# A vision-transformer kernel: six experts' float32 products as three passes of rounded parts

## The chip, the cores and the metric

The kernel runs on all 8 NeuronCores of one Trainium2 chip. Each core takes 4 of the 32 images and works alone; no data goes between cores. The time is device microseconds of the slowest core. TensorE multiplies, VectorE and ScalarE empty its accumulators (PSUM) and do the elementwise work, GpSimd does small sums and broadcasts in SBUF, and SyncE (SP) issues most of the DMAs. In the profile these are PE (with PEld for its weight loads), DVE, ACT, POOL and SP.

## The reference, cut to what matters

```
h = patches(x) @ W_proj + b_proj;  h = [cls_tok, h]                    # 65 tokens of 192 an image
h = h + attention(layernorm(h))                                        # 12 heads of 64, causal
x2 = layernorm(h)
scores  = sigmoid(x2 @ gate_weight.T);  s = scores + gate_bias         # 8 experts, 4 groups of 2
groups  = the best 2 groups by the sum of their two s;  idx = the best 2 experts within them
w       = scores[idx] / (sum + 1e-6)
y       = sum over experts e of  w_e * (silu(x2 @ w1_e.T) * (x2 @ w3_e.T)) @ w2_e.T
z       = (silu(x2 @ sw1.T) * (x2 @ sw3.T)) @ sw2.T                    # shared expert
out     = h + y + z                                                    # float32
```

## The kernel before, in words

A core has 256 patch tokens in two tiles of 128 (t = 0 and 1) and one class token, which is the same for all images up to the last step, since a causal class token sees itself alone. It is computed once, as column 128 of x2 and of the hidden values: `TC` = 257 columns. `x2_a` holds the first 128 of the 192 features as rows, `x2_d` the other 64, twice, in rows 0 to 63 and again in 64 to 127. So a product with the rest of w1 can run in the upper half of the array beside the product with the rest of w3 in the lower half.

The feed-forward part handles nine experts, number 0 being the shared one. The table `FFN` lists its 8 steps n: step 0 takes experts 0 to 2 for tile 0 and the class token, step 1 experts 0 to 2 for tile 1, and steps 2 to 7 one expert each (3 to 8), all 257 columns, with the PSUM bank pair each uses (4, 2, 6, 0, 4, 2). For a step `hidden_a(n)` (L491) issues the products with 128 rows, `hidden_d(n)` (L506) the rests; ScalarE's `silu_of(n)` (L667) follows, then VectorE's `product(n)` (L853), which adds 1 to `f_prod` and frees the banks. TensorE's order is written out by hand (L586 to L614): all hidden_a of a batch, then all hidden_d of it.

The router: `gate_a` and `gate_d` (L476, L483) give three times 8 scores in bank 2, ScalarE takes the exponential (L715) and loads the table for silu, VectorE's `route` (L818) does 16 small steps, with product(0) issued in step 8 and product(1) in step 15. `gate_exp` says that bank 2 is free.

After the last batch `down(c, t)` (L517) multiplies the hidden values of expert c with w2, 18 products in turn over 8 banks, and VectorE adds each to `y_out` with its weight `g_w` (`add_down`, L859). Ahead of the last expert's two, TensorE does `class_down` (L528), one product with `ysum`.

GpSimd makes `ysum` by itself (L279 to L296): for the experts in three groups of three it multiplies w2 with the class token's hidden column and weight, and adds up. A group waits for `f_prod`: 1, then 5, then 8 products done, the first group for the router too. Earlier GpSimd raises the variances of the layer norms to the power -0.5 (L222), copies the class column into `cxb` (L273, L275) for gate_a(2) and gate_d(2), and sums up the class token's attention output (L256 to L268). Each of its steps waits for the one before.

A product of float32 operands is shown in the profile as two MATMUL records.

Of the kernel before, what the change touches and what calls it, by code (L numbers as in the profile page):

```python
# [5 lines left out]
F32 = mybir.dt.float32  # L6
# [14 lines left out]
def vit_tower(nc, first, second, rows, rows_b, w_qk, w_v, w_o, w_ffn, w_2, out):  # L21
# [25 lines left out]
    with ExitStack() as ctx:  # L47
# [9 lines left out]
        def bank(n):  # L57
# [18 lines left out]


# [20 lines left out]
        x2_a, x2_d = (sb(n, [P, TC]) for n in ("x2_a", "x2_d"))  # L98
        silu = sb("silu", [P, 3, HH * (P + 1)])
        hid = sb("hid", [P, NE, TC])  # L100
# [29 lines left out]
        d_qk = [sem(f"d_qk{n}") for n in range(2)]  # L130
        d_ffn = [sem(f"d_ffn{n}") for n in range(3)]
# [16 lines left out]
            "z_done", "z_act", "z_dve", "wo_done", "xn2_done", "x2_turned", "x2_act", "x2_dve", "cxb_done"))  # L148
        gate_done, gate_exp, gate_step = (sem(n) for n in ("gate_done", "gate_exp", "gate_step"))
# [10 lines left out]
            (c, 1, 0, TC, b) for c, b in ((3, 4), (4, 2), (5, 6), (6, 0), (7, 4), (8, 2))]  # L160
        NGS = 16

# [21 lines left out]
        @block.sync  # L184
        def _(sp):
            for n in range(3):
                sp.dma_start(pix0[:, 2 * n:2 * n + 2, :], first[n]).then_inc(d_pix0[n], 16)
            for n in range(2):
                sp.dma_start(pix1[:, 3 * n:3 * n + 3, :], second[n]).then_inc(d_pix1[n], 16)

            sp.dma_start(wqk[:, 0, :], w_qk[0]).then_inc(d_qk[0], 16)
            sp.wait_ge(d_pix0[1], 16)
            sp.dma_start(wqk[:, 1, :], w_qk[1]).then_inc(d_qk[1], 16)
# [12 lines left out]
            sp.dma_start(out[IMG:IMG + P, :], y_out[:, 0, :]).then_inc(stored, 16)  # L206
            sp.wait_ge(y_added, NT * NE)
            sp.dma_start(out[IMG + P:IMG + 2 * P, :], y_out[:, 1, :]).then_inc(stored, 16)
            sp.wait_ge(stored, 48)

        @block.gpsimd
        def _(pool):
# [30 lines left out]
            pool.wait_ge(d_qk[0], 16)  # L243
# [24 lines left out]
            nc.gpsimd.tensor_tensor(osum[0:1, 0], osum[0:1, 0], bo_row[:], ALU.add).then_inc(osum_done, 1)  # L268
            inverse_deviation(c_mv[:, 1, 1:2], c_step, 9)
# [5 lines left out]
            nc.gpsimd.tensor_copy(cxb[:, 1, :], x2_d[:, CLS:CLS + 1].to_broadcast([P, P])).then_inc(cxb_done, 1)  # L275

# [22 lines left out]
        def _(pe):  # L299
# [183 lines left out]
            def gate_d(g):  # L483
                d = x2_d[0:DR, tile_columns(g)] if g < 2 else cxb[0:DR, 1, :]
# [132 lines left out]
        def _(act):  # L617
# [95 lines left out]
            nc.scalar.copy(x2_a[:, P + 1:TC], bank(4)[:, 0:P]).then_inc(x2_act, 1)  # L713
            act.wait_ge(gate_done, 1)
# [7 lines left out]
        def _(dve):  # L722
# [191 lines left out]
            keep_x2_d(1)  # L914
            dve.wait_ge(consts, 3)
# [89 lines left out]
```

## Time and profile before

| what | value |
|---|---|
| time, median of 3 runs | 65.81 us (65.39 to 65.88) |
| profiled execution's own time | 65.45 us |
| its spans, fastest and slowest core | 62.5 and 63.7 us |
| busy on core 1: PE, PEld, DVE, ACT, POOL | 58.9, 46.5, 34.6, 21.3, 23.2 us |
| HBM read | 6.42 MB, all landed before half of the span |

The profile is one execution. All its times are microseconds from the span's start, on core 1, the slowest. "Busy" is the time in which an engine has an instruction in hand; a releaser, behind "<-", is the instruction whose end let the next one start. The execution's time holds 1.75 us that lie outside the span.

### The profile page before, as it was taken

Reading aid. Unit: us, or ns where it says so; the run is one execution under the profiler, and the core shown is the slowest. Engines: PE = TensorE matmul, PEld = TensorE weight load, DVE = VectorE, ACT = ScalarE, POOL = GpSimd, SP = SyncE. Lnnn points to the kernel's source line nnn. Section 1 sums busy time; section 2 is a strip of 40 time slices with the busy share of each in tenths; the row PEclk is TensorE's granted clock in tenths of the full one; section 3 lists DMA queues with packets and bytes.
Section 4 is the critical chain, followed back from the end, with each engine's and each line's share of the span. In section 5 each row is a group of like instructions: output and inputs, shape, how many; then the busy total and the mean of one; then the engine's idle time right before and its main releaser. Section 6 shows DMA issues by size and latency. Waiting matters only on the chain.

```text
span 63.7 us, 1488 instructions; the slowest of 8 cores (62.5 to 63.7 us)
## 1 busy us (share of the span) xinstructions
PE 58.9 (93%) x573; PEld 46.5 (73%) x573; DVE 34.6 (54%) x111; ACT 21.3 (34%) x61; POOL 23.2 (36%) x54
## 2 busy tenths in 40 slices
PE   5999999799999999999999798999999999999920
PEld 1359667699879897564698796899867787899900
DVE  0044104854165568589765937310598900999950
ACT  0700002226595495839390401010860702400000
POOL 5437003060001999940003031500001599988200
PEclk9999999999999999999999999999999999999999
DMA  0597999999999852000000000000000000000003
GB/s 0 168 258 196 267 295 285 301 342 321 336 364 305 320 213 80 4 0 5 10 0 0 5 0 0 0 10 0 0 0 0 0 0 0 0 5 0 0 20 106
DMA packets 2187, 6.71 MB, mean 105 GB/s; under 512 B 250, under 2 KB 772, under 8 KB 2180
## 3 DMA queue, kind: packets, MB, share of 16 engines
q1 hardware_dynamic: 2168, 6.61, 33.4%
q8 instruction: 4, 0.07, 0.4%
q14 instruction: 3, 0.02, 0.1%
q10 hardware_dynamic: 12, 0.00, 0.0%
HBM read 6.42 MB, written 0.20 MB: 104 GB/s over the span
## 4 chain that ended last, share of the span: by engine, by line
PE 61%; DMA 13%; DVE 10%; issue 6%; SPq 3%; ACT 2%; DVEq 1%
DMA pix<-second 13%; PE pair L503 11%; PE pair L467 7%; PE pair L355 5%; PE pair L338 5%; PE pair L513 5%; PE pair L366 4%; PE pair L346 4%; DVE y_out L871 4%; PE pair L321 4%; DVE hid L857 3%; PE pair L373 3%; PE pair L450 2%; PE pair L421 2%; PE pair L308 2%
## 5 line engine op out<-in xcount | busy, mean ns | idle before, releaser
L503 PE MATMUL pair<-x_a,wffn 128*128 128x257 f32 (+2 forms) x48 | 9.2, 338 | 0.4 <-ACT x_a L711 0.3
L503 PEld LDWEIGHTS pair<-x_a,wffn 128*128 128x128 f32 x48 | 7.1, 190 | 1.8 <-DVE hid L857 0.8
L526 PE MATMUL pair<-w,hid 128*128 128x192 f32 x36 | 6.3, 329 | 0.0
L222 POOL TENSOR_TENSOR mv<-mv,power 128x1 f32<-128x1 f32 x4 | 2.2, 550 | 10.8 <-DVE mv L747 10.8
L526 PEld LDWEIGHTS pair<-w,hid 128*128 128x128 f32 x36 | 5.8, 190 | 0.3 <-issue 0.3
L302 PE MATMUL pair<-const-bfloat16-1.0 128*128 128x512 bf16 x13 | 5.0, 551 | 0.8 <-PEq L994 0.8
L308 PEld LDWEIGHTS pair<-pix 128*128 128x128 f32 x24 | 4.5, 213 | 1.6 <-DMA pix<-first 1.1
L308 PE MATMUL pair<-pix 128*128 128x192 f32 x24 | 5.3, 363 | 0.1
L513 PE MATMUL pair<-x_d,wffn 64*128 64x257 f32 (+2 forms) x48 | 5.4, 344 | 0.0
L871 DVE SCALAR_TENSOR_TENSOR y_out<-pair,g_w,y_out 128x192 f32<-128x192 f32 x16 | 5.4, 408 | 0.0
L857 DVE TENSOR_TENSOR hid<-pair,silu 128x257 f32<-128x257 f32 (+2 forms) x8 | 3.5, 454 | 3.1 <-ACT silu L672 3.0
L636 ACT ACTIVATE q<-pair,wqk 128x128 f32<-128x128 f32 x12 | 3.5, 365 | 4.6 <-PE pair L357 4.6
L672 ACT ACTIVATE silu<-pair 128x257 f32<-128x257 f32 (+2 forms) x8 | 3.2, 406 | 5.3 <-PE pair L513 5.1
L513 PEld LDWEIGHTS pair<-x_d,wffn 64*128 64x128 f32 x48 | 4.0, 186 | 0.9 <-issue 0.7
L467 PE MATMUL pair<-wo,z 128*128 128x192 f32 x24 | 4.3, 329 | 0.4 <-ACT z L663 0.4
L467 PEld LDWEIGHTS pair<-wo,z 128*128 128x128 f32 x24 | 3.8, 190 | 0.5 <-ACT z L663 0.5
L338 PE MATMUL pair<-x_a,wqk 128*128 128x128 f32 x24 | 3.6, 286 | 0.3 <-ACT x_a L620 0.3
L222 POOL TENSOR_TENSOR c_mv<-c_mv,power 4x1 f32<-4x1 f32 x2 | 1.1, 540 | 7.8 <-DVE c_mv L731 7.8
L355 PE MATMUL pair<-x_d,wqk 64*128 64x128 f32 x24 | 3.7, 289 | 0.0
L357 PE MATMUL pair<-xs_d,wqk 64*128 64x128 f32 x24 | 3.7, 289 | 0.0
L302 PEld LDWEIGHTS pair<-const-bfloat16-1.0 128*128 128x128 bf16 x13 | 1.5, 126 | 3.0 <-issue 2.7
L770 DVE TENSOR_REDUCE smax<-pair 128x6 f32<-128x390 f32 x4 | 2.2, 561 | 2.5 <-PE pair L421 2.5
(140 smaller groups left out, 109.9 us busy)
## 6 DMA issues: line engine op xcount, KB each, us to landing
wffn<-w_ffn SPq DMA_DIRECT2D x3, 576.0 KB, 11.7
wqk<-w_qk SPq DMA_DIRECT2D x2, 588.0 KB, 8.5
pix<-first SPq DMA_DIRECT2D x3, 320.0 KB, 5.3
w<-w SPq DMA_DIRECT2D x1, 864.0 KB, 14.0
wv<-w_v SPq DMA_DIRECT2D x1, 576.0 KB, 8.6
wo<-w_o SPq DMA_DIRECT2D x1, 576.0 KB, 9.6
pix<-second SPq DMA_DIRECT2D x2, 192.0 KB, 7.5
out<-y_out SPq DMA_DIRECT2D x2, 96.0 KB
```

Of the source, the lines that this page charges most:

```text
L302: pe.matmul(dst[:, 0:columns], warm, nc.const_aps.tensor(1.0, [P, columns], BF16), start=True, stop=True)
L308: mm = pe.matmul(bank(t)[:, 0:D], x, pix0[:, c, 0:D], start=(t == 0 and c == 0), stop=(c == KC - 1))
L338: pe.matmul(bank(b)[:, j * P:(j + 1) * P], wqk[:, half, j * P:(j + 1) * P], x_a[:, t, :], start=(j == 0), stop=False, skip_group_check=True)
L355: pe.matmul(bank(b)[:, j * P:(j + 1) * P], wqk[0:DR, half, c], x_d[:, t, :], start=False, stop=True, skip_group_check=True)
L357: mm = pe.matmul(bank(b + 1)[:, j * P:(j + 1) * P], wqk[DR:P, half, c], xs_d[DR:P, t, :], start=False, stop=True, skip_group_check=True)
L467: mm = pe.matmul(bank(2 + t)[:, 0:D], z[:, j, t, :], wo[:, j, :], start=(j == 0), stop=(j == HP - 1))
L503: pe.matmul(bank(b + m)[:, i * width:(i + 1) * width], wffn[:, g, w:w + P], x2_a[:, x0:x0 + width], start=(i == 0), stop=False, skip_group ...
L513: mm = pe.matmul(bank(b + m)[:, i * width:(i + 1) * width], wffn[rows, g, w:w + P], x2_d[rows, x0:x0 + width], start=False, stop=True, ski ...
L526: mm = pe.matmul(down_bank(c, t)[:, 0:D], hid[:, c, tile_columns(t)], w2[:, c, :], start=True, stop=True)
L636: ins = nc.scalar.activation(q[:, jj, t * P:(t + 1) * P], bank(4 + 2 * (n % 2))[:, j * P:(j + 1) * P], ACT.Identity, bias=bq[:, jj:jj + 1])
L857: nc.vector.tensor_tensor(hid[:, c0:c0 + count, x0:x0 + width], bank(b + 1)[:, 0:count * width].rearrange("p (e c) -> p e c", c=width), si ...
L871: ins = nc.vector.scalar_tensor_tensor(out=y_out[:, t, :], in0=src, scalar=g_w[:, t, c - 1:c], in1=y_out[:, t, :], op0=ALU.mult, op1=ALU.add)
```

## The change: what it does

1. **Rounded parts.** A float32r tile holds float32 numbers rounded to fewer mantissa bits. The weights of experts 3 to 8 are split into `w_hi` (rounded) and `w_lo` (the rounded remainder), x2 likewise into `xa_hi`, `xa_lo`, `xd_hi`, `xd_lo`. A float32 product of these steps becomes three float32r products: hi with hi, hi with lo, lo with hi. They have 258 columns, the last of them zero.
2. **Who splits.** GpSimd rounds and subtracts for experts 3 to 5, three slices of 384 columns, after the class token's attention sum and ahead of the layer norms' powers. For experts 6 to 8 ScalarE rounds, after its z copies, and VectorE subtracts, ahead of the router. For x2 ScalarE rounds ahead of the router's exponential, and GpSimd subtracts behind `cxb`.
3. **TensorE's order.** Batches are now steps 1, 2, 3 and 4, 5, 6, 7 (before: 1 alone, 2 to 4, 5 to 7). `gate_d(1)` comes right behind `gate_a(1)`, on all 128 rows (the gate's lower 64 weight rows are zero). The class token's two transposes go ahead of project(1).
4. **Loads.** The first half of `w_qk` is loaded in two pieces, 768 and 408 columns, with a semaphore each.

```diff
@@ sync
-            sp.dma_start(wqk[:, 0, :], w_qk[0]).then_inc(d_qk[0], 16)
+            sp.dma_start(wqk[:, 0, 0:2 * HF], w_qk0_a).then_inc(d_qk[0], 16)
+            sp.dma_start(wqk[:, 0, 2 * HF:], w_qk0_d).then_inc(d_qk0_d, 16)
...
@@ gpsimd, behind the attention sum
+            nc.gpsimd.memset(x2_a[:, TC:TC + 1], 0.0)
+            nc.gpsimd.memset(x2_d[:, TC:TC + 1], 0.0).then_inc(x2_pad, 1)
+            pool.wait_ge(d_ffn[1], 16)
+            for c in W_PARTS:
+                step(nc.gpsimd.tensor_copy(w_hi[:, 0, c], wffn[:, 1, c]))
+                ins = nc.gpsimd.tensor_tensor(w_lo[:, 0, c], wffn[:, 1, c], w_hi[:, 0, c].bitcast(F32), ALU.subtract)
+            ins.then_inc(w_split, 1)
...
@@ gpsimd, behind cxb
+            pool.wait_ge(x2_hi, 1)
+            nc.gpsimd.tensor_tensor(xa_lo[:], x2_a[:], xa_hi[:].bitcast(F32), ALU.subtract).then_inc(x2_lo, 1)
+            pool.wait_ge(x2_hi, 2)
+            nc.gpsimd.tensor_tensor(xd_lo[:], x2_d[:], xd_hi[:].bitcast(F32), ALU.subtract).then_inc(x2_lo, 1)
...
@@ gate_d
-                mm = pe.matmul(bank(2)[:, g * NR:(g + 1) * NR], d, gate_w[0:DR, 1, :], start=False, stop=True,
+                rows = P if g == 1 else DR
+                d = x2_d[0:rows, tile_columns(g)] if g < 2 else cxb[0:rows, 1, :]
+                mm = pe.matmul(bank(2)[:, g * NR:(g + 1) * NR], d, gate_w[0:rows, 1, :], start=False, stop=True,
...
@@ hidden_a
+                if n >= 2:
+                    g, e = divmod(c0, EG)
+                    pe.wait_ge(w_split, g)
+                    pe.wait_ge(x2_lo, 1)
+                    for m in range(2):
+                        w = slice((2 * e + m) * P, (2 * e + m + 1) * P)
+                        dst = bank(b + m)[:, 0:width]
+                        pe.matmul(dst, w_hi[:, g - 1, w], xa_hi[:], start=True, stop=False, skip_group_check=True)
+                        pe.matmul(dst, w_hi[:, g - 1, w], xa_lo[:], start=False, stop=False, skip_group_check=True)
+                        pe.matmul(dst, w_lo[:, g - 1, w], xa_hi[:], start=False, stop=False, skip_group_check=True)
+                    return
...
@@ hidden_d
+                    pe.wait_ge(x2_lo, 2)
+                    for wt, xt in ((w_hi, xd_hi), (w_hi, xd_lo), (w_lo, xd_hi)):
+                        for m in range(2):
+                            rows = slice(m * DR, (m + 1) * DR)
+                            mm = pe.matmul(bank(b + m)[:, 0:width], wt[rows, g - 1, w], xt[rows, :], start=False,
+                                           stop=(wt is w_lo), skip_group_check=True)
+                    mm.then_inc(f_done, 1)
...
@@ tensor, the order
             pe.wait_ge(x2_act, 2)
             gate_a(1)
-            hidden_a(1)
             pe.wait_ge(x2_dve, 2)
             gate_d(1)
-            hidden_d(1)
-            for n in (2, 3, 4):
+            for n in (1, 2, 3):
                 hidden_a(n)
-            for n in (2, 3, 4):
+            for n in (1, 2, 3):
                 hidden_d(n)
-            for n in (5, 6, 7):
+            for n in (4, 5, 6, 7):
                 hidden_a(n)
-            for n in (5, 6, 7):
+            for n in (4, 5, 6, 7):
                 hidden_d(n)
...
@@ scalar
+            act.wait_ge(d_ffn[2], 16)
+            for c in W_PARTS:
+                ins = nc.scalar.copy(w_hi[:, 1, c], wffn[:, 2, c])
+            ins.then_inc(w_hi_set, 1)
             act.wait_ge(x2_turned, 3)
...
+            nc.scalar.copy(xa_hi[:], x2_a[:]).then_inc(x2_hi, 1)
+            act.wait_ge(x2_dve, 2)
+            nc.scalar.copy(xd_hi[:], x2_d[:]).then_inc(x2_hi, 1)
             act.wait_ge(gate_done, 1)
...
@@ vector, ahead of route
+            dve.wait_ge(w_hi_set, 1)
+            dve.wait_ge(w_split, 1)
+            for c in W_PARTS:
+                ins = nc.vector.tensor_tensor(w_lo[:, 1, c], wffn[:, 2, c], w_hi[:, 1, c].bitcast(F32), ALU.subtract)
+            ins.then_inc(w_split, 1)
```

TensorE between the gate's first products and the second batch, before (`wffn` are the unsplit weights; L480 and L485 are the gate, L503 hidden_a, L513 hidden_d):

```order
L480 MATMUL pair<-wqk,x_a 128x8 [waits x2_act]
L503 MATMUL pair<-x_a,wffn 128x128 [waits d_ffn0]
...
L485 MATMUL pair<-wqk,x_d 128x8 [waits x2_dve]
L513 MATMUL pair<-x_d,wffn 128x128 x6
L503 MATMUL pair<-x_a,wffn 128x257 [waits d_ffn1]
...
L503 MATMUL pair<-x_a,wffn 128x257 [waits d_ffn1,gate_exp]
...
L503 MATMUL pair<-x_a,wffn 128x257 [waits d_ffn1,f_prod]
...
L513 MATMUL pair<-x_d,wffn 128x257 x6
L503 MATMUL pair<-x_a,wffn 128x257 [waits d_ffn2,f_prod]
```

The same place in the change (L501 and L508 are the gate, L537 and L558 float32 products, L528 to L530 the three passes, L549 those of a rest):

```order
L501 MATMUL pair<-wqk,x_a 128x8 [waits x2_act]
L508 MATMUL pair<-wqk,x_d 128x8 [waits x2_dve]
L537 MATMUL pair<-x_a,wffn 128x128 [waits d_ffn0]
...
L528 MATMUL pair<-xa_hi,w_hi 128x258 [waits x2_lo,w_split]
...
L528 MATMUL pair<-xa_hi,w_hi 128x258 [waits x2_lo,w_split,gate_exp]
...
L558 MATMUL pair<-x_d,wffn 128x128 x6
L549 MATMUL pair<-xd_hi,w_hi 128x258 [waits x2_lo]
...
L549 MATMUL pair<-xd_lo,w_hi 128x258 x2
L549 MATMUL pair<-xd_hi,w_lo 128x258 x2
...
L528 MATMUL pair<-xa_hi,w_hi 128x258 [waits x2_lo,w_split,f_prod]
```

The gate's last product (x_d) has moved ahead of step 1's products, and step 4, which was the third of its batch (the row that waits for d_ffn1 and f_prod), is now the first of the last batch.

GpSimd between the attention sum (L268, now L275) and the class sum, before:

```order
L268 TENSOR_TENSOR osum<-osum,bo_row 1x192 [waits pool_step]
L222 TENSOR_TENSOR c_mv<-c_mv,power 4x1 [waits c_step]
L222 TENSOR_TENSOR mv<-mv,power 128x1 [waits ln2_0]
L222 TENSOR_TENSOR mv<-mv,power 128x1 [waits ln2_1]
L273 COPY cxb<-x_a 128x128 [waits x2_act]
L275 COPY cxb<-x_d 128x128 [waits x2_dve]
L283 COPY hidc<-hid 128x1 [waits f_prod,d_w2]
```

and in the change:

```order
L281 CAST w_hi<-wffn 128x384 [waits d_ffn1]
L282 TENSOR_TENSOR w_lo<-wffn,w_hi 128x384 [waits pool_step]
...
L229 TENSOR_TENSOR c_mv<-c_mv,power 4x1 [waits c_step]
L229 TENSOR_TENSOR mv<-mv,power 128x1 [waits ln2_0]
...
L288 COPY cxb<-x_a 128x128 [waits x2_act]
L290 COPY cxb<-x_d 128x128 [waits x2_dve]
L292 TENSOR_TENSOR xa_lo<-x_a,xa_hi 128x258 [waits x2_hi]
L294 TENSOR_TENSOR xd_lo<-x_d,xd_hi 128x258 [waits x2_hi]
L302 COPY hidc<-hid 128x1 [waits f_prod,d_w2]
```

Casts and subtractions (three of each, the pattern shown once) stand ahead of the first power, two subtractions behind the copies into cxb.

## Rows read from the trace of the kernel before

**Rows 1.** The page's head, engines and granted clock

```profile
span 63.7 us, 1488 instructions; the slowest of 8 cores (62.5 to 63.7 us)
PE 58.9 (93%) x573; PEld 46.5 (73%) x573; DVE 34.6 (54%) x111; ACT 21.3 (34%) x61; POOL 23.2 (36%) x54
...
PEclk9999999999999999999999999999999999999999
```

**Rows 2.** The page's chain of waits, shares of the span

```profile
PE 61%; DMA 13%; DVE 10%; issue 6%; SPq 3%; ACT 2%; DVEq 1%
```

**Rows 3.** Windows, steps 2 to 7: length, each engine's busy time

```profile
core 1: us, PE busy (x) PEld busy (x) DVE busy (x) ACT busy (x) POOL busy (x), PEclk, DMA share, GB/s
...
50.12:52.91 2.79, 2.79 (x14) 2.19 (x12) 0.96 (x3) 0.45 (x2) 2.56 (x4) 1.00 0.00 0
...
sum 8.92, PE 8.86 PEld 6.46 DVE 5.46 ACT 3.63 POOL 4.47; mean PE 2.21 PEld 1.61 DVE 1.37 ACT 0.91 POOL 1.12
```

**Rows 4.** Line 503: a record's ns, least/median/most, first and last start, forms

```profile
L503 PE MATMUL pair<-x_a,wffn x48: 275/379/484, 39.1 to 52.6; 128*128 128x257 f32 x24, 128*128 128x129 f32 x12, 128*128 128x128 f32 x12
```

**Rows 5.** TensorE in order: start, length, line, names, [idle before <-releaser]

```profile
42.89 1.58 PE L503 MATMUL pair<-x_a,wffn 128*128 128x128 f32 x12
...
43.08 1.39 PE L503 MATMUL pair<-x_a,wffn 128*128 128x128 f32 x11
...
44.40 0.27 PE L485 MATMUL pair<-wqk,x_d 64*128 64x8 f32 x1
...
50.44 2.55 PE L503 MATMUL pair<-x_a,wffn 128*128 128x257 f32 x11
...
54.41 5.47 PE L526 MATMUL pair<-w,hid 128*128 128x192 f32 x32
59.72 0.49 PE L532 MATMUL pair<-ysum,ones 128*128 128x192 f32 x2
```

**Rows 6.** ScalarE in order

```profile
38.74 0.27 ACT L711 COPY x_a<-pair 128x129 f32<-128x129 f32 x1 [2.56 <-PE pair L585]
...
44.83 0.19 ACT L715 ACTIVATE g_t<-pair 128x24 f32<-128x24 f32 x1 [3.22 <-PE pair L485]
...
53.66 1.25 ACT L672 ACTIVATE silu<-pair 128x257 f32<-128x257 f32 x3 [3.05 <-PE pair L513]
```

**Rows 7.** VectorE in order

```profile
41.44 0.29 DVE L815 COPY x_d<-pair 128x128 f32<-128x128 f32 x1 [0.65 <-PE pair L321]
45.12 0.18 DVE L837 TENSOR_SCALAR g_sc<-g_t 128x24 f32<-128x24 f32 x1 [3.38 <-ACT g_t L715]
...
49.32 0.53 DVE L857 TENSOR_TENSOR hid<-pair,silu 128x384 f32<-128x384 f32 x1
...
49.97 1.10 DVE L857 TENSOR_TENSOR hid<-pair,silu 128x257 f32<-128x257 f32 x3
54.08 1.30 DVE L857 TENSOR_TENSOR hid<-pair,silu 128x257 f32<-128x257 f32 x3 [3.00 <-ACT silu L672]
...
60.63 0.72 DVE L871 SCALAR_TENSOR_TENSOR y_out<-pair,g_w,y_out 128x192 f32<-128x192 f32 x2
```

**Rows 8.** GpSimd in order

```profile
33.96 0.54 POOL L222 TENSOR_TENSOR c_mv<-c_mv,power 4x1 f32<-4x1 f32 x1 [6.15 <-DVE c_mv L731]
...
51.52 0.19 POOL L286 TENSOR_TENSOR hidc<-hid,g_w 128x3 f32<-128x3 f32 x1
...
53.01 1.40 POOL L290 TENSOR_TENSOR ysum<-ysum 128x576 f32<-128x576 f32 x1
...
58.70 0.59 POOL L296 TENSOR_TENSOR ysum<-ysum 128x192 f32<-128x192 f32 x1
```

**Rows 9.** Lines 783 and 258: least/median/most ns, first and last start

```profile
L783 DVE TENSOR_TENSOR pn<-s,rsum x4: 559/564/795, 20.7 to 30.4; 128x384 f32<-128x384 f32 x4
L258 POOL TENSOR_TENSOR osum<-wo,vcol x6: 502/503/821, 20.6 to 23.2; 128x192 f32<-128x192 f32 x6
```

**Rows 10.** Windows of core 5 at the end, columns as in rows 3

```profile
60.22:62.50 2.28, 0.00 (x1) 0.00 (x0) 0.50 (x2) 0.00 (x0) 0.00 (x0) 1.00 0.26 88
62.50:63.00 0.50, 0.00 (x0) 0.00 (x0) 0.00 (x0) 0.00 (x0) 0.00 (x0) 0.56 0.00 0
```

More of the change, by code:

```diff
@@ L18, with vit_tower @@
 SUM_EPS = 1e-06
-def vit_tower(nc, first, second, rows, rows_b, w_qk, w_v, w_o, w_ffn, w_2, out):
+def vit_tower(nc, first, second, rows, rows_b, w_qk0_a, w_qk0_d, w_qk1, w_v, w_o, w_ffn, w_2, out):
     D = out.shape[1]
@@ L75, in vit_tower @@
         w2 = sb("w2", [P, NE, D])
+        w_hi, w_lo = (sb(n, [P, 2, 3 * EG * P], F32R) for n in ("w_hi", "w_lo"))
+        xa_hi, xa_lo, xd_hi, xd_lo = (sb(n, [P, TC + 1], F32R) for n in ("xa_hi", "xa_lo", "xd_hi", "xd_lo"))
         bq, bk, bv = (wqk[:, 0, 3 * HF + n * HP:3 * HF + (n + 1) * HP] for n in range(3))
@@ L97, in vit_tower @@
         z = sb("z", [P, HP, NT, P])
-        x2_a, x2_d = (sb(n, [P, TC]) for n in ("x2_a", "x2_d"))
+        x2_a, x2_d = (sb(n, [P, TC + 1]) for n in ("x2_a", "x2_d"))
         silu = sb("silu", [P, 3, HH * (P + 1)])
-        hid = sb("hid", [P, NE, TC])
+        hid = sb("hid", [P, NE, TC + 1])
         stats1, stats2 = (sb(n, [P, NT, 6]) for n in ("stats1", "stats2"))
@@ L130, in vit_tower @@
         d_qk = [sem(f"d_qk{n}") for n in range(2)]
+        d_qk0_d = sem("d_qk0_d")
         d_ffn = [sem(f"d_ffn{n}") for n in range(3)]
@@ L148, in vit_tower @@
             "z_done", "z_act", "z_dve", "wo_done", "xn2_done", "x2_turned", "x2_act", "x2_dve", "cxb_done"))
+        w_split, w_hi_set, x2_hi, x2_lo, x2_pad = (sem(n) for n in ("w_split", "w_hi_set", "x2_hi", "x2_lo", "x2_pad"))
         gate_done, gate_exp, gate_step = (sem(n) for n in ("gate_done", "gate_exp", "gate_step"))
@@ L159, in vit_tower @@
         FFN = [(0, EG, 0, P + 1, 6), (0, EG, P + 1, P, 0)] + [
-            (c, 1, 0, TC, b) for c, b in ((3, 4), (4, 2), (5, 6), (6, 0), (7, 4), (8, 2))]
+            (c, 1, 0, TC + 1, b) for c, b in ((3, 4), (4, 2), (5, 6), (6, 0), (7, 4), (8, 2))]
         NGS = 16
+        W_PARTS = [slice(m * EG * P, (m + 1) * EG * P) for m in range(3)]
         Z_PARTS = [(0, slice(0, HP), 4), (1, slice(0, HH), 6), (1, slice(HH, HP), 4)]
@@ L242, in _ @@
             inverse_deviation(mv1[:, 1, 1:2], ln1[1], 3)
-            pool.wait_ge(d_qk[0], 16)
+            pool.wait_ge(d_qk0_d, 16)
             nc.gpsimd.tensor_copy(k[:, :, :, NQ], bk.unsqueeze(2).to_broadcast([P, HP, IMG])).then_inc(kcls_set, 1)
@@ L351, in queries_and_keys_d @@
                 b = 4 + 2 * (n % 2)
+                if n == 0:
+                    pe.wait_ge(d_qk0_d, 16)
                 pe.wait_ge(x1_act, 2 * t + 2)
@@ L507, in hidden_d @@
                 c0, count, x0, width, b = FFN[n]
+                if n >= 2:
+                    g, e = divmod(c0, EG)
+                    w = slice((2 * EG + e) * P, (2 * EG + e + 1) * P)
+                    pe.wait_ge(x2_lo, 2)
[5 more added lines that the diff above has]
+                    mm.then_inc(f_done, 1)
+                    return
                 for i in range(count):
@@ L580, in _ @@
             attend(1)
-            project(1)
-            turn_tile(0, xn2, xn2_done, 0, x2_turned)
+            pe.wait_ge(pt_kept, 4)
             pe.wait_ge(c_step, 11)
@@ L586, in _ @@
                              ).then_inc(x2_turned, 1)
+            project(1)
+            turn_tile(0, xn2, xn2_done, 0, x2_turned)
             pe.wait_ge(x2_act, 1)
@@ L713, in _ @@
             nc.scalar.copy(x2_a[:, P + 1:TC], bank(4)[:, 0:P]).then_inc(x2_act, 1)
+            act.wait_ge(x2_act, 2)
+            act.wait_ge(x2_pad, 1)
+            nc.scalar.copy(xa_hi[:], x2_a[:]).then_inc(x2_hi, 1)
+            act.wait_ge(x2_dve, 2)
+            nc.scalar.copy(xd_hi[:], x2_d[:]).then_inc(x2_hi, 1)
             act.wait_ge(gate_done, 1)
@@ L979 @@
                            np.broadcast_to(np.asarray(L0_ffn_gate_bias), (128, 8))], 1)
+    qk0 = np.concatenate([both(w_q[:, :half], w_k[:, :half]), b_heads], 1)
     arrays = {
@@ L984 @@
         "rows_b": np.stack([np.asarray(L0_tok_b_proj), np.asarray(L0_attn_b_O)]),
-        "w_qk": np.stack([np.concatenate([both(w_q[:, :half], w_k[:, :half]), b_heads], 1),
-                          np.concatenate([both(w_q[:, half:], w_k[:, half:]), gate], 1)]),
+        "w_qk0_a": qk0[:, :2 * half],
+        "w_qk0_d": qk0[:, 2 * half:],
+        "w_qk1": np.concatenate([both(w_q[:, half:], w_k[:, half:]), gate], 1),
         "w_v": both(w_v[:, :half], w_v[:, half:]),
```

3 lines of the change are left out of this document (1 added, 2 removed).

## The prediction, as it was made

> **What bounds the kernel now.** I read the page first. The span of the slowest core, core 1, is 63.7 us (the fastest has 62.5) and TensorE is busy for 93% of it, at full granted clock [rows 1]. The chain of waits says the same: 61% of it is matmul, VectorE has 10% [rows 2]. So fewer TensorE passes look like time won. But a share is an average, and the change touches one stage; so I went on to windows of that stage, then through each engine in order of time. Experts 3 to 8 take 8.92 us of TensorE [rows 3]. Within a batch the records of 257-column float32 products follow each other every (2.55 - 0.38)/10 = 0.217 us, those of 128-column products every (1.39 - 0.28)/10 = 0.111 us [rows 4, 5]. A float32 product is two records, each with its own weight load, so 0.111 us is also an upper bound of a weight load.
>
> Then the end. TensorE's 16 down products run from 54.41 on, VectorE adds them at its heels, and the class token's product starts at 59.72 [rows 5]. That product needs GpSimd's sum over the nine experts, whose last addition starts at 58.70 and takes 0.59 us: it ends at 59.29 [rows 8]. **GpSimd is off the chain by 0.43 us**, and that is the number to keep. Its chain comes to the middle three experts (3 to 5) at 51.52 [rows 8], and from there it is ten instructions, one behind the other, to 59.29: 7.77 us. The last three experts' products end at 55.4 [rows 7], before GpSimd comes to them.
>
> **The change part by part.**
>
> *The passes.* Every product with the first 128 rows of x becomes three rounded ones, 36 in all; the 64-row rests, which run two at a time in the two halves of the array, become 18 pairs. No row shows such a pass. Half of a 257-column record gives 0.108 us for one pass over 257 columns; that is the lower end. The upper end is a rounded pass that costs what a whole float32 record costs, 0.217. I take 0.112, as a record of two 128-column passes moves 256 columns in just this time. 54 slots of 0.112 are 6.05 us, against 36 of 0.217 = 7.8 before; the other 1.1 of the 8.92 are switches between full and half array (0.2 each: 2.79 less 12 x 0.217 in [rows 3]) and a wait on a product.
>
> *The order.* The gate of tile 1 (gate_d) moves from 44.40 to just ahead of hidden_a(1), at 42.89 [rows 5]: 1.5 us earlier. The exponential at 44.83 [rows 6] and the router at 45.12 [rows 7] follow, to 43.3 and 43.6. The router's product(1) starts 4.20 us behind its first instruction [rows 7]: now 47.8, done 48.3. TensorE: hidden_a(1) from 43.1 to 44.5; 12 slots, to 45.9; the rests of n = 1, 2, 3, to 47.5; hidden_a(4) to 48.4, where it meets product(1) nearly without a wait; hidden_a(5) to (7), 18 slots, to 50.4; then a switch and three slots, so that the rest of n = 4 is done at 51.2. From there to its product's end it takes 0.9 us: silu starts at 53.66 and the first product, of 0.43, at 54.08 [rows 6, 7]. So expert 5, now first of the **second** batch, is ready at 52.1; before it was third of the first, and ready at 49.97 + 1.10 = 51.07 [rows 7].
>
> *Who gains and who waits.* TensorE is ready for the down products at 52.1 rather than 54.41, VectorE is through with its products at 53.4 rather than 55.4, and 16 downs later TensorE stands at the class product at 57.5. But GpSimd needs expert 5 for its second group: 52.1 + 0.1 + 7.77 = 60.0. The class product, queued in front of the last expert's two downs, starts there, with a weight load that nothing has hidden. Before, the last addition started 1.24 us behind the class product (the second of the two at 60.63 [rows 7], at 60.96); with 0.1 for the cold start it now starts at 61.3. **That is 0.3 us later, though TensorE and VectorE come 2.0 us sooner.** No store moves with respect to it.
>
> *What else is added.* ScalarE: three casts of 384 columns before the copy at 38.74, ahead of which it idles 2.56 us [rows 6]; at 0.43 each, as its silu of 257 columns has 0.42, they are hidden, and with less than 1.3 us of cover they would delay x2. Two more of 258 columns, 0.4 each, end near 42.4: hidden. GpSimd: three casts and three subtractions of 384 columns in the 6.15 us of idleness before 33.96 [rows 8]. Between 0.59 for 192 and 1.40 for 576 columns [rows 8] a subtraction is 1.0 us, a cast between 0.5 and 1.0: 4.8 to 6.3 us in all. At the upper end VectorE's class normalisation and project(1) behind it slip by 0.1; I take 0. The class transposes ahead of project(1) are two short records in its wait for z; what they free at x2_a (0.3 us) is swallowed by gate_a(2), which waits for GpSimd's broadcast anyway. The split weight load is one more issue of 0.4 us in SP's queue, ahead of a wait that SP had; on core 1 the images land last, so I count 0, and up to 0.2 either way.
>
> *VectorE's three subtractions* of 384 columns (0.5 us each, as the like has 0.56 [rows 9], overlapped by some hundredths) stand ahead of the router, behind the copy that ends at 41.73 [rows 7]: until 43.2, 0.4 us before the router could start. This cover is thin, for GpSimd does its own two subtractions of 258 columns (0.73 us each, of which 0.57 in reading) from 42.1 on. The trace shows what happens when the two meet: a VectorE instruction with both inputs in SBUF took 0.795 instead of 0.56 us, and GpSimd's beside it 0.821 instead of 0.502 [rows 9]: each waited out the other. Lower bound: they miss each other, 0. Upper: VectorE waits for both, 2 x 0.57 less 0.4 of cover, 0.75. I take 0.2, one meeting, as nearest to [rows 9].
>
> **Sum:** 0.3 + 0.2 = +0.5 us, a span of 64.2. The profiled execution took 65.45 us; the median of the three runs shown is 65.81, so the forecast is 65.81 + 0.5 = **66.3 us**. The Trainium skill, page "SBUF — State Buffer", section "Who interferes with whom", has the two engines share one port as an exclusive lock, the second "fully blocks" until the first is done. [Rows 9] agree in kind. Taken strictly, with GpSimd first both times, the sum would be 0.3 + 0.75 and the time 66.9 us; with no lock at all 66.1.
>
> **Rivals.**
>
> 1. *VectorE is held up for longer* (slower). Both of GpSimd's subtractions fall in front of VectorE's second and third; the router starts at 44.1 to 44.3, product(1) ends at 48.8 to 49.0, hidden_a(5) waits and pays 0.1 for a cold start, and expert 5 slips by 0.4 to 0.9 more: 66.5 to 67.2 us. It decides once VectorE waits for over 0.4 us. For it: [rows 9], and GpSimd's even chance to come first. Two of VectorE's probabilities, at about 29 and 30, now meet GpSimd's splitting too. Against: of the two such instructions that ran beside GpSimd's work only one was held up [rows 9]. Chance 0.26.
> 2. *A rounded pass costs more than 0.112* (slower). 45 slots lie ahead of expert 5: at 0.16 each +2.2 us, at 0.217 +4.7, so 68.5 to 71. For it: nothing in the trace bounds the pass from above. Against: one pass over 258 columns can hardly need more than two over 128. Chance 0.08.
> 3. *The clock falls in the new gap* (slower). TensorE would stand idle from 57.6 to 60.0. On core 5 the granted clock fell between 62.50 and 63.00, the last matmul having ended at 60.22 [rows 10]: 2.3 to 2.8 us of idleness did it. Six records at half clock are 6 x 0.166 = 1.0 us at most: 67.3. Against: only a core whose clock falls early in the gap pays, and not every core is the slowest. Chance 0.06.
> 4. *GpSimd's chain does not bind* (faster): the class sum starts earlier than I place it. Then the end moves with VectorE, by up to 2.0 us: 63.8 to 65.1. For it: TensorE's and VectorE's work does shrink. Against: I find no earlier release of the second group than product(4), and 51.1 would be needed where I count 52.1. Chance 0.08.
>
> The forecast itself, a shift of 0 to 0.65 us with the gain lost at the class product, keeps 0.52.
>
> **Numbers.** A measurement of this kernel tells about 1%, 0.66 us, from no change. Slower by more: 0.25 of rival 1, 0.08, 0.05, and the forecast's tail of 0.05: 0.43. Faster: 0.07. Same: 0.50. The range, 65.5 to 67.3, takes in rivals 1 and 3 and the port's bounds (66.1 and 66.9), and leaves out rival 2 and rival 4.
>
> **What would show it.** Passes: 258-column rounded records 0.112 us apart. Order: exponential near 43.3, router between 43.6 and 44.1. Meetings: some of VectorE's three subtractions longer than 0.56 or GpSimd's two longer than 0.73. The heart: product(4) ending at 52.1 to 52.6, GpSimd's last addition ending at 60.0 to 60.5, and ahead of the class product an idle TensorE of over 2 us that GpSimd ends, VectorE idle beside it. Should the class product follow the downs without a gap, the forecast's mechanism is wrong; should GpSimd's last addition end before 59.3, the kernel is faster.

## The result, and the profile after

The changed kernel takes 66.87 us (median of 4 runs, 66.65 to 66.94), the kernel before beside it 65.84: a ratio of 1.017, 95% interval 1.012 to 1.022. Timed once more on another chip it was 66.89 to 65.51, ratio 1.022 (1.019 to 1.026). That is slower, by 1.0 to 1.4 us; the forecast was +0.5 us in a range that reached to 67.3. (All ratios, and both times of this second comparison and of its partner in experiment 6, leave out slow executions, in which one die had a lower clock or the time was over 1.5% above the fastest.) The profile is of the execution that took 66.65 us, against 65.45 before: 1.2 us more.

The cores come to their first query product at different times, 11.09 to 12.42 us in the two profiles compared here (10.98 to 14.44 in those of all kernels below), and so I count from its start ("rel" from here on; it stands at 12.42 on core 1 of before, 12.03 on core 6 and 11.77 on core 4 of after). So counted, the eight cores of each of the two kernels agree to a few hundredths up to the class product. In some of the kernels below single cores stand 0.2 to 1.4 us later than the rest; figures in rel times are those of the cores that agree. The page of the changed kernel shows core 0, whose span of 64.8 us is next to that of core 6, the longest (64.9): head, engines, clock and shares of the chain, to be held against [rows 1, 2].

```profile
span 64.8 us, 1560 instructions; the slowest of 8 cores (63.3 to 64.9 us)
PE 58.1 (90%) x597; PEld 47.7 (74%) x597; DVE 37.8 (58%) x114; ACT 23.2 (36%) x66; POOL 30.2 (47%) x64
...
PEclk9999999999999999999999999999999999999955
...
PE 65%; DVE 14%; POOL 12%; issue 3%; ACT 1%; POOLq 1%
```

GpSimd has entered the chain with 12%, and the clock row has ended below 9. TensorE in order on core 6; start, length, line and names (lines 528 to 530 are the passes of hidden_a, 549 those of hidden_d, 571 the down products, 577 the class product):

```profile
48.48 0.39 PE L528 MATMUL pair<-xa_hi,w_hi 128*128 128x258 f32 x1 [0.24 <-DVE hid L910]
...
48.94 0.28 PE L528 MATMUL pair<-xa_hi,w_hi 128*128 128x258 f32 x1
49.06 0.28 PE L529 MATMUL pair<-xa_lo,w_hi 128*128 128x258 f32 x1
49.18 0.28 PE L530 MATMUL pair<-xa_hi,w_lo 128*128 128x258 f32 x1
...
52.29 0.28 PE L549 MATMUL pair<-xd_hi,w_lo 64*128 64x258 f32 x2
52.52 5.46 PE L571 MATMUL pair<-w,hid 128*128 128x192 f32 x32
60.34 0.69 PE L577 MATMUL pair<-ysum,ones 128*128 128x192 f32 x2 [2.36 <-POOL ysum L315]
60.83 1.48 PE L571 MATMUL pair<-w,hid 128*128 128x192 f32 x4
```

TensorE is at the downs at 52.52, rel 40.49, where it was at rel 41.99 before [rows 5]: 1.5 us sooner. Then it stands idle for 2.36 us ahead of the class product, which starts at rel 48.31, where it was at rel 47.30 before. VectorE of the same core, from the subtractions (971) over the router's first step (890) to the products (910):

```profile
41.26 2.02 DVE L971 TENSOR_TENSOR w_lo<-wffn,w_hi 128x384 fp32r<-128x384 f32 x3
43.21 0.70 DVE L890 TENSOR_SCALAR g_sc<-g_t 128x24 f32<-128x24 f32 x1
...
47.90 0.53 DVE L910 TENSOR_TENSOR hid<-pair,silu 128x384 f32<-128x384 f32 x1
...
51.94 1.52 DVE L910 TENSOR_TENSOR hid<-pair,silu 128x258 f32<-128x258 f32 x4 [2.63 <-ACT silu L716]
```

And GpSimd: the subtractions for x2 (292, 294), then its sum from the middle experts (305) to its last addition (315):

```profile
41.81 1.06 POOL L292 TENSOR_TENSOR xa_lo<-x_a,xa_hi 128x258 fp32r<-128x258 f32 x1 [1.50 <-ACT xa_hi L764]
42.83 1.05 POOL L294 TENSOR_TENSOR xd_lo<-x_d,xd_hi 128x258 fp32r<-128x258 f32 x1
...
52.52 0.20 POOL L305 TENSOR_TENSOR hidc<-hid,g_w 128x3 f32<-128x3 f32 x1 [2.50 <-DVE hid L910]
...
59.70 0.59 POOL L315 TENSOR_TENSOR ysum<-ysum 128x192 f32<-128x192 f32 x1
```

GpSimd waits for expert 5's product, which ends at rel 40.34 (before: 38.66), and from 52.52 to 60.29 its ten instructions take the 7.77 us they took before [rows 8]. They start at rel 40.49, before at 39.10, as GpSimd was still busy with the first group then: 1.39 us later. Before, TensorE came 0.43 us after the sum; now it waits for it, so that 1.0 us is left. The place of the loss is the one predicted. Its size is not: the class product is 1.0 us late, and four of the eight cores also do their last records at half clock. The end of the span stands at rel 51.24 before, at rel 52.21 to 52.27 on the four cores that kept full clock, and at 52.48, 52.59, 52.83 and 53.08 on the others.

### The profile page after: what moved, and what is told of

Same layout as the page of the kernel before. It is cut to its first block, busy times and chain, and to the rows that moved or that the text cites. A ratio compares the mean times of both kernels' runs of the same rounds, so it can differ in the third digit from the quotient of the medians.

```text
span 64.8 us, 1560 instructions; the slowest of 8 cores (63.3 to 64.9 us)
## 1 busy us (share of the span) xinstructions
PE 58.1 (90%) x597; PEld 47.7 (74%) x597; DVE 37.8 (58%) x114; ACT 23.2 (36%) x66; POOL 30.2 (47%) x64
## 4 chain that ended last, share of the span: by engine, by line
PE 65%; DVE 14%; POOL 12%; issue 3%; ACT 1%; POOLq 1%
PE pair L321 8%; PE pair L327 7%; PE pair L488 6%; PE pair L376 5%; PE pair L357 5%; PE pair L387 4%; PE pair L365 4%; PE pair L340 4%; POOL ysum L306 4%; DVE w_lo L971 3%; PE pair L471 3%; PE pair L394 3%; POOL ysum L309 2%; PE pair L442 2%; DVE hid L910 2%
## 5 line engine op out<-in xcount | busy, mean ns | idle before, releaser
L716 ACT ACTIVATE silu<-pair 128x258 f32<-128x258 f32 (+2 forms) x8 | 3.0, 409 | 5.5 <-PE pair L549 3.8
L910 DVE TENSOR_TENSOR hid<-pair,silu 128x258 f32<-128x258 f32 (+2 forms) x8 | 3.4, 454 | 2.7 <-ACT silu L716 2.6
L528 PE MATMUL pair<-xa_hi,w_hi 128*128 128x258 f32 x12 | 3.7, 308 | 0.2 <-DVE hid L910 0.2
L686 ACT ACTIVATE k<-pair,wqk 128x128 f32<-128x128 f32 x12 | 3.6, 386 | 0.0
L306 POOL TENSOR_TENSOR ysum<-w,hidc 128x576 f32<-128x576 f32 x3 | 3.4, 1149 | 0.2
L357 PEld LDWEIGHTS pair<-x_a,wqk 128*128 128x128 f32 x24 | 3.0, 191 | 0.6 <-issue 0.6
L537 PE MATMUL pair<-x_a,wffn 128*128 128x129 f32 (+1 forms) x24 | 3.2, 283 | 0.2 <-ACT x_a L759 0.2
```

What stands on the lines that cost most here:

```text
L306: step(nc.gpsimd.tensor_tensor(ysum[:, c0:c1], w2[:, c0:c1], hidc[:, c0:c1].unsqueeze(2).to_broadcast([P, 3, D]), ALU.mult))
L357: pe.matmul(bank(b)[:, j * P:(j + 1) * P], wqk[:, half, j * P:(j + 1) * P], x_a[:, t, :], start=(j == 0), stop=False, skip_group_check=True)
L528: pe.matmul(dst, w_hi[:, g - 1, w], xa_hi[:], start=True, stop=False, skip_group_check=True)
L686: ins = nc.scalar.activation(k[:, jj, 2 * t:2 * t + 2, 0:NQ], bank(5 + 2 * (n % 2))[:, j * P:(j + 1) * P].rearrange("p (i c) -> p i c", c=NQ),
L910: nc.vector.tensor_tensor(hid[:, c0:c0 + count, x0:x0 + width], bank(b + 1)[:, 0:count * width].rearrange("p (e c) -> p e c", c=width), si ...
```

## The experiments

Each kernel is the change with one edit, unless it says otherwise. All ratios are to the kernel before, with 95% intervals. Experiment 1, the kernel with passes of 3, that of 4 in the change's order and the first timing of 6 ran on one chip (before 65.86 us); experiments 2 and 5, the float32 kernel of 3 and the mended order of 4 on a second (65.65); the last two timings of 6 on a third (65.51).

**1. The class product without GpSimd's sum.**

```diff
-                pe.wait_ge(ysum_done, 1)
                 pe.wait_ge(y_added, NT * 5 + 1)
-                pe.matmul(bank(0)[:, 0:D], ones[:], ysum[:, 0, :], start=True, stop=True).then_inc(yc_done, 1)
+                pe.matmul(bank(0)[:, 0:D], ones[:], osum[:, 0, :], start=True, stop=True).then_inc(yc_done, 1)
```

> The change, but the class token's product does not wait for GpSimd's class sum: it multiplies osum, which has long been there, so the class token's feed-forward part is left out of its row. GpSimd still does the whole sum, and nobody waits for it. Counted from a core's first query product, the change's class product starts at 48.3 us and ends the program at 52.25 where the clock did not fall. Theory (GpSimd's sum sets the end): class product at about 45.9, straight behind the downs, no fall of the clock among the last matmuls, end at 49.9, time 64.0 to 64.5, 2.4 to 2.9 below the change. Rival (the rounded passes or the new order cost the time on TensorE): end at 51.5 or later, time over 65.8. Rival (memory or store tail): the end stays near 52.2.

Measured: 64.28 us, ratio 0.974 (0.967 to 0.982). TensorE and GpSimd on core 4:

```profile
57.64 0.49 PE L576 MATMUL pair<-osum,ones 128*128 128x192 f32 x2
...
59.52 0.59 POOL L315 TENSOR_TENSOR ysum<-ysum 128x192 f32<-128x192 f32 x1
```

GpSimd ends as late as in the change, but nobody waits, and the end comes at rel 49.7, 2.5 us sooner. So everything that the change saves on TensorE and VectorE is there, and the one wait for GpSimd's sum takes all of it and 1.0 us more.

**2. Who pays for it: the order alone.** The kernel *before* with the new order of TensorE, float32 throughout, nothing split.

```diff
-            hidden_a(1)
             pe.wait_ge(x2_dve, 2)
             gate_d(1)
-            hidden_d(1)
-            for n in (2, 3, 4):
+            for n in (1, 2, 3):
                 hidden_a(n)
...
-            for n in (5, 6, 7):
+            for n in (4, 5, 6, 7):
                 hidden_a(n)
...
```

> The kernel before with the change's order of TensorE alone (the gate's last product ahead of step 1, batches 1 to 3 and 4 to 7), all products in float32, nothing split. My theory: the new place of expert 5 is what costs, and the passes only soften it. Expert 5's rest now stands behind the first products of steps 5 to 7, 12 records of 0.217 us = 2.6 us more; it saves about 0.5 us by being the first product of its batch instead of the third. So its product ends 2.0 us later than in the kernel before, GpSimd's sum with it, and the class product (47.30 from the first query product before) starts at 49.0 to 49.4; the time is before + 1.8, 67.6 us (67.2 to 68.1). Rival: the passes and the splitting are what costs, the order is harmless: then 65.3 to 66.0 us, as before.

Measured: 68.04 us, ratio 1.035 (1.028 to 1.042). Core 4, the class product's wait:

```profile
53.46 0.19 POOL L286 TENSOR_TENSOR hidc<-hid,g_w 128x3 f32<-128x3 f32 x1 [3.49 <-DVE hid L855]
...
61.25 0.59 PE L532 MATMUL pair<-ysum,ones 128*128 128x192 f32 x2 [2.13 <-POOL ysum L296]
```

Expert 5's product ends at rel 41.12, 2.5 us later than before, and the class product starts at rel 49.05. The class product is 1.75 us later and not 2.5, because before, GpSimd was busy until rel 39.10 in any case and its sum was ready 0.43 us early. With no pass and no splitting in it this kernel is 2.4 us slower by the medians, and 1.8 us by the ends at full clock (rel 53.0 and 51.24); on three of its cores, the slowest among them, the clock fell ahead of the last matmul, which would account for the 0.4 us by which the time came out above the 67.6 expected. Either way the place of expert 5 costs more than the whole change does, and the passes give 0.8 (the ends, rel 53.0 and 52.2) to 1.2 us (the medians) of it back.

**3. The order mended.** Step 4 is a batch by itself, ahead of 5 to 7: once in the change with its passes, once in the float32 kernel of experiment 2.

```diff
-            for n in (4, 5, 6, 7):
+            hidden_a(4)
+            hidden_d(4)
+            for n in (5, 6, 7):
                 hidden_a(n)
-            for n in (4, 5, 6, 7):
+            for n in (5, 6, 7):
                 hidden_d(n)
```

> The change, with step 4 (expert 5) as a batch of its own ahead of steps 5 to 7; nothing else. Theory (expert 5's place in the last batch delays GpSimd's second group): expert 5's product ends near 37.7 us from the first query product instead of 40.34, GpSimd goes from group one to group two without idling, its last addition ends near 45.9 instead of 48.24, the class product follows the downs with a gap under 0.3, the clock stays, and the end comes at 49.9 to 50.3: time 64.2 to 64.8. TensorE pays one more pair of switches, 0.2 to 0.4, but no longer waits 0.24 for product(1). Rival (GpSimd itself has become slower, or the clock and not the sum makes the end): GpSimd's last addition past 47.5, time 66 or more.

> As the order alone, float32 and nothing split, but step 4 stands as a batch of its own ahead of 5 to 7. Beside e3_expert5_first (64.21 us), which differs from it by the three passes and the splitting alone, it says what the passes are worth where the order is good. My theory: the gate 1.5 us earlier removes the wait for product(1), about 0.3 us, and expert 5 is ready 0.4 us earlier than in the kernel before (38.66 from the first query product): class product at 46.9 to 47.3, time 65.3 to 65.8 us, so the passes are worth 1.2 to 1.5 us of e3's 1.65. Rival: the order is the whole gain and the passes only replace one cost by another: 64.2 to 64.5 us.

Measured with passes: 64.21 us, ratio 0.974 (0.968 to 0.980). Measured in float32: 65.56 us, ratio 0.999 (0.996 to 1.002). The end of GpSimd's sum and the class product, core 4 of the kernel with passes and then core 4 of the float32 one:

```profile
57.77 0.59 POOL L315 TENSOR_TENSOR ysum<-ysum 128x192 f32<-128x192 f32 x1
...
58.42 0.59 PE L577 MATMUL pair<-ysum,ones 128*128 128x192 f32 x2
```

```profile
58.01 0.60 POOL L296 TENSOR_TENSOR ysum<-ysum 128x192 f32<-128x192 f32 x1
59.01 0.49 PE L532 MATMUL pair<-ysum,ones 128*128 128x192 f32 x2
```

With passes expert 5 is ready at rel 37.66 and GpSimd runs through from one group to the next; the class product starts 0.06 us behind its sum, with no idle time worth a note on either engine. In float32 TensorE comes 0.40 us after the sum: it is the bound, as it was before. So a good order is worth nothing by itself, and the passes in a good order are worth 1.3 us by the ends at full clock (rel 51.1 and 49.83), 1.4 by the times and 1.6 by the ratios. In the change's order they give 0.8 to 1.2 us against a loss of 1.8 to 2.4. The first expectation for the float32 kernel holds, its rival falls.

**4. The port.** GpSimd's two subtractions for x2 are held until VectorE's three are done, in the change and in the mended order.

```diff
+            pool.wait_ge(w_split, 2)
             pool.wait_ge(x2_hi, 1)
```

> The change, with one more wait: GpSimd's two subtractions for x2 wait until VectorE has done its three for the weights, so the two engines do not read SBUF together there. Theory (port): VectorE's three take 1.5 us instead of 2.02, the router's first step 0.18 instead of 0.70, product(1) starts 0.5 us earlier, expert 5's product ends 0.35 to 0.5 earlier, and so does GpSimd's last addition and the end: time 66.4 to 66.6 against 66.87. Rival (VectorE's subtractions are slow for another reason, float32r output or the weights' layout): nothing moves on VectorE, and TensorE may wait 0.1 to 0.5 for the later x2 parts: 66.9 to 67.3.

> e3_expert5_first with GpSimd's two subtractions for x2 held back until VectorE's three are done. My theory: GpSimd's sum and TensorE end together in e3 (no gap ahead of the class product), so what the port costs is worth at most the 0.2 us that product(1) comes earlier, and only as far as both gain: 63.95 to 64.2 us. Rival: in e3 the wait for product(1) isn't there for TensorE (it does step 1 to 3's rests meanwhile), then no gain: 64.2 us, or up to 0.2 us worse, since the rests of step 2 wait for the later subtraction of x_d.

Measured in the change: 66.78 us, ratio 1.011 (1.006 to 1.015). In the mended order: **63.75 us, ratio 0.972 (0.968 to 0.976)**, the fastest kernel of all (its interval overlaps that of the mended order alone, and the two ran on different chips; the ends at full clock, rel 49.65 and 49.83, tell them apart, by 0.18 us and not by the 0.46 between the times). In the change's order too the times, 66.78 against 66.87, show nothing, and the reading rests on the traces. First the least, median and greatest ns of the instructions in the change itself (core 6), then the same place with the subtractions apart (core 4):

```profile
L971 DVE TENSOR_TENSOR w_lo<-wffn,w_hi x3: 548/550/1086, 41.3 to 42.2; 128x384 fp32r<-128x384 f32 x3
```

```profile
41.53 1.49 DVE L972 TENSOR_TENSOR w_lo<-wffn,w_hi 128x384 fp32r<-128x384 f32 x3
43.47 0.40 DVE L891 TENSOR_SCALAR g_sc<-g_t 128x24 f32<-128x24 f32 x1 [0.45 <-ACT g_t L769]
...
44.24 0.33 DVE L893 TENSOR_TENSOR g_s<-g_sc,wqk 128x24 f32<-128x24 f32 x1
...
43.10 0.73 POOL L293 TENSOR_TENSOR xa_lo<-x_a,xa_hi 128x258 fp32r<-128x258 f32 x1 [2.53 <-DVE w_lo L972]
43.79 0.74 POOL L295 TENSOR_TENSOR xd_lo<-x_d,xd_hi 128x258 fp32r<-128x258 f32 x1
```

Moved apart, VectorE's three take 1.49 us instead of 2.02 and GpSimd's two 0.73 each instead of 1.06. But now the router's first and third steps (0.18 each when undisturbed) meet them, and take 0.40 and 0.33. Product(1) comes 0.18 us sooner and so does everything behind it (on six of the eight cores of the change's order; two had come to this place 0.2 us late); in both kernels the end at full clock moves by 0.15 to 0.2 us. So the meeting of the two engines is confirmed as a cost. This way of keeping the engines apart buys a third of it back. Of the expected 0.35 to 0.5 us the rest went into a new meeting at the router's first step. In the mended order (core 4) GpSimd then runs from the router's weights on without a gap, and the class product follows on its heels:

```profile
48.22 0.19 POOL L306 TENSOR_TENSOR hidc<-hid,g_w 128x2 f32<-128x2 f32 x1 [2.00 <-DVE g_w L907]
...
56.91 0.59 POOL L316 TENSOR_TENSOR ysum<-ysum 128x192 f32<-128x192 f32 x1
...
57.56 0.59 PE L578 MATMUL pair<-ysum,ones 128*128 128x192 f32 x2
```

**5. What a pass costs.** Two of the three passes of each product with 128 rows go over 130 columns only.

> The change with the second and third pass over only 130 of the 258 columns in the products with 128 rows (24 of the 36 passes; the correction terms of the other 128 columns are left out, so the output is less exact). It asks what sets the 0.120 us between rounded passes. If it is the columns that pass (258 at 2.4 GHz are 0.108 us), a short pass follows its neighbour after 0.06 to 0.07 us, and the 15 passes of this kind ahead of expert 5's rest save 0.8 us, of which the time shows up to 0.8 (66.1 us). If it is the weight load of 128 columns or a fixed cost of a pass, the distance stays 0.11 to 0.12 and the time at 66.9 us. A third way: rounded passes of few columns are slower per column, then the distance rises above 0.12.

Measured: 66.61 us, ratio 1.015 (1.010 to 1.020). Core 4, one product and the start of the next:

```profile
49.53 0.33 PE L528 MATMUL pair<-xa_hi,w_hi 128*128 128x258 f32 x1
49.70 0.22 PE L529 MATMUL pair<-xa_lo,w_hi 128*128 128x130 f32 x1
49.77 0.28 PE L530 MATMUL pair<-xa_hi,w_lo 128*128 128x130 f32 x1
49.88 0.33 PE L528 MATMUL pair<-xa_hi,w_hi 128*128 128x258 f32 x1
```

Three passes with 518 columns take 0.35 us here and 0.34 in the products behind, with 774 columns 0.36 (3 x 0.120, above). A short pass does start its neighbour after 0.07 us, but the next one then waits for 0.11, and a full pass is followed after 0.17: with a third of the columns gone the mean distance only falls from 0.120 to 0.114. That is the expectation's second case (the time, 66.61 us, lies between those of its first two): a pass has a floor that isn't its columns. Records with 128 columns, which follow each other after 0.111 us [rows 5], stand near the same floor. The weight loads of the same stretch, one for each pass, do not follow the uneven starts of the passes:

```profile
49.59 0.19 PEld L529 LDWEIGHTS pair<-xa_lo,w_hi 128*128 128x128 f32 x1
49.71 0.19 PEld L530 LDWEIGHTS pair<-xa_hi,w_lo 128*128 128x128 f32 x1
49.82 0.19 PEld L528 LDWEIGHTS pair<-xa_hi,w_hi 128*128 128x128 f32 x1
49.93 0.19 PEld L529 LDWEIGHTS pair<-xa_lo,w_hi 128*128 128x128 f32 x1
```

They start evenly, every 0.11 to 0.12 us, which points to them as the cause; no run separates them from another fixed cost of a pass. The last 0.006 to 0.009 us go with the columns. Expert 5's product ends 0.2 us sooner (rel 40.13; core 4, shown for its rows, was 0.56 us late at product(1) already).

**6. The clock in the gap.** Eight dummy matmuls of 512 columns stand ahead of the class product's wait. I timed it twice, the second time with the change itself beside it.

```diff
-                pe.wait_ge(ysum_done, 1)
                 pe.wait_ge(y_added, NT * 5 + 1)
+                keep_warm(8, bank(0))
+                pe.wait_ge(ysum_done, 1)
```

> The change, with eight bfloat16 matmuls of 512 columns without use in TensorE's wait ahead of the class product (bank 0, which that product overwrites). They fill about 1.7 of the 2.4 us. Theory (on four of eight cores the clock fell between 60.0 and 61.3 because of the wait, and their last matmuls ran at half clock): no core shows a fall ahead of its last matmul, all cores end 52.2 to 52.3 us behind their first query product, where four ended at 52.5 to 53.1; time 66.1 to 66.5 against 66.87. Rival (the fall is not caused by the idle stretch but by a limit of power or by the rounded passes): the same cores or others fall as before, time 66.8 or more.

> The change itself once more, beside the next kernel, to learn what the fall of the clock ahead of the class product costs. Its end without a fall stands 52.21 to 52.27 us behind the first query product, and 52.5 to 53.1 on the four cores where the granted clock fell ahead of the last matmul. Theory: it is part of the time of most executions; the time comes out at 66.6 to 66.9 us again, 0.2 to 0.5 above what full clock on all cores would give. Rival: the four falls of that profile were an accident; then no core or one falls here before its last matmul, and the time stays the same all the same.

> The change with eight dummy matmuls of 512 bfloat16 columns ahead of the class product's wait, which fill 1.9 us of its idle gap (as in e4_kept_warm), beside c1_change_again on the same chip. Theory: no core's granted clock falls to half before its last matmul, so the slowest core gains what the fall cost it, 0.2 to 0.5 us: 66.2 to 66.6 us, below the change by as much. Rival: nothing is gained, because the slowest core is another one or the dummies bring a lower clock with them (0.81 was seen on cores 0 to 3 with them): 66.7 to 67.0 us.

Measured first: 66.95 us, ratio 1.014 (1.009 to 1.020), which shows nothing. Then, side by side: the change 66.89 us, 1.022 (1.019 to 1.026); with the dummies 66.51 us, 1.016 (1.012 to 1.020). Windows of the gap and of the last records, from the profiles of this second pair, core 3 of the change and core 4 with dummies (length, busy time of PE, PEld, DVE, ACT and POOL, granted clock):

```profile
57.70:60.00 2.30, 0.00 (x0) 0.00 (x0) 0.53 (x2) 0.00 (x0) 2.03 (x4) 1.00 0.00 0
60.18:62.19 2.01, 2.01 (x6) 1.50 (x6) 0.76 (x2) 0.00 (x0) 0.00 (x0) 0.50 0.00 1
```

```profile
57.70:60.00 2.30, 1.69 (x7) 0.60 (x6) 0.53 (x2) 0.00 (x0) 2.03 (x4) 1.00 0.00 0
60.00:61.30 1.30, 1.24 (x6) 0.95 (x6) 0.65 (x2) 0.00 (x0) 0.00 (x0) 1.00 0.00 0
```

The same six records take 1.24 us at 1.00 (2.4 GHz). On core 3 of the change they start at 60.02 and take 2.17 us, all but the first 0.16 of them at a granted 0.50 (1.2 GHz). Ahead of its last matmul the clock fell so on four of the eight cores in the first profile of the change and on five in the second, between 59.7 and 62.1 us; with the dummies it did on none, in either run. The medians of the second pair lie 0.38 us apart, though single runs of the two overlap and their intervals overlap a little. That is the best price I have for the fall: some 0.4 us. In the first run the gain did not show. There cores 0 to 3 had a granted 0.81 from about 56.5 us on, and the cores with full clock ended at rel 52.25 to 52.33 (one at 52.55), as in the change.

## Why the prediction was right, and where it fell short

By its own steps, in rel times (core 1's times less 12.42):

| step | predicted | measured |
|---|---|---|
| exponential, router | 30.9, 31.2 | 30.87, 31.17 |
| VectorE's three subtractions, then router's first step | 1.5 and 0.18, +0.2 for one meeting | 2.02 and 0.70 |
| product(1) starts | 35.4 (+0.2) | 35.86 |
| a rounded pass follows its neighbour after | 0.112 | 0.120 |
| expert 5's product ends | 39.7 (+0.2) | 40.34 |
| TensorE starts the downs | 39.7 (+0.2) | 40.49 |
| GpSimd from there | 7.77 | 7.77 |
| last addition ends | 47.6 (+0.2) | 48.24 |
| clock in the gap | 1.00 | 0.50 ahead of the last matmul on 4 of 8 cores |

**The mechanism held.** Expert 5 is first of a later batch, GpSimd's sum comes later by as much, and what TensorE gains is idled away ahead of the class product. Experiment 1 shows the wait, 2 that the order makes it, 3 that a different place for step 4 removes it. TensorE gained 1.5 us and not the 2.0 forecast, which cost nothing, as GpSimd ends the wait; the forecast gap of 2.4 us came out at 2.36 because both its ends were late.

**Two terms of the sum were too small.** Expert 5 came 0.46 us later than the forecast, its +0.2 included. The meeting of VectorE and GpSimd at what the prediction calls the port is 0.3 of it. I had counted one meeting ahead of the router, covered by 0.4 us. Two took place: GpSimd's first subtraction beside VectorE's third (1.086 us instead of 0.55), and its second beside the router's first step, a small instruction with one input, which took 0.70 instead of 0.18. The first was covered, as the router started exactly on time; the second stands on the path and had no term. Rival 1 had its price, 0.4 us and more of waiting, but with the wrong place: it saw the router *start* late. (Its other point came true without a cost: beside GpSimd's splitting two of VectorE's multiplications of 384 columns took 0.70 and 1.13 us instead of 0.56, and the exponential still came on time.) The pass is the rest: 21 slots between product(1) and expert 5's rest, 0.008 us each, are 0.17 us. Taking half a float32 record with 128 columns as the model of a full pass missed this, as such a record stands near the floor that experiment 5 shows. "One pass over 258 columns can hardly need more than two over 128" was wrong by 7%.

The rule of the Trainium skill that I cited (page "SBUF — State Buffer", section "Who interferes with whom"), an exclusive lock under which the second engine waits the first one out, fits these rows better than my +0.2 did: VectorE's third subtraction grew by 0.54 and the router's first step by 0.52, GpSimd's two by 0.33 each. The strict reading gave 66.9 us. But it came to that by another sum, with GpSimd first both times and VectorE's subtractions as what waits.

**The third was a rival that came true.** The fall of the clock had a chance of 0.06 and a bound of 1.0 us. It fell on four and on five of the eight cores in the two profiles, which put the end 0.83 us later on the worst core of the first, and is worth about 0.4 of the time in the second comparison. From the one core of [rows 10] I had 2.3 to 2.8 us of idleness ahead of a fall, and a forecast gap of 2.4; that was nearer to even odds than to one in seventeen.

So +1.0 at full clock (0.5 forecast, 0.46 from port and pass), and some 0.4 for the clock in the second comparison. The first, with +1.03 in all, leaves no room for the clock, though it fell on four cores in the profile; that stays open. "Within 1%" was my likeliest class; the interval says slower by over 1%. Two marks were named and narrowly missed: in core 1's times of before, product(4) was to end at 52.1 to 52.6 and GpSimd's sum at 60.0 to 60.5, and they ended at 52.76 and 60.66.

## What to carry to other kernels

An engine that is off the chain by 0.4 us is a second chain. When its input moves from the third place of one batch to the first of the next, follow it first, because work saved on the busiest engine counts only as far as that chain moves too. Here one reordering of two lines turned 66.9 us into 64.2. And an idle gap that a change opens ahead of the last matmuls should be costed twice, once as waiting and once at half clock: after the 2.4 us of this one the clock fell on about half of the cores.

## What the runs showed of the hardware

- A VectorE instruction of 24 columns with one input, which takes 0.18 us, took 0.70 beside GpSimd's subtraction of 258 columns (0.40 where the two overlapped less), and one of 384 columns 1.09 instead of 0.55. In these rows a small operation is held up as long as a large one.
- A float32r pass over 258 columns follows its neighbour after 0.120 us, at 64 rows two at a time as well; mixed with passes of 130 columns the mean is 0.114. A float32 record over 257 columns has 0.217 [rows 4, 5]. Three rounded passes thus cost 0.36 us where a float32 product costs 0.43.
- GpSimd needs 1.00 us to subtract 384 columns and 0.49 to 0.84 to round them; ScalarE rounds three times 384 in 1.34. VectorE needs 0.55 for the subtraction.
- On one chip cores 0 to 3 had a granted clock of 0.81 from about 56.5 us on, in all four kernels run there; in the profiles from the other chips it was 1.00 through all of this work, until TensorE idled. It cost the mended order 0.16 us on these cores (end at rel 49.99 against 49.83). What sets it these runs do not show.
